# Causal attention by strips of 32 rows with masks by halves, and products without a reader in three waits of TensorE

## The diff under test

The scores of a batch become four products of 32 rows each (a strip: four heads of 8) with 512 columns of queries, so that `head_blocks` makes 512 columns for a batch and not 2048, and every batch has a tile of its own. Two strips make a half; VectorE masks half a batch (two banks, of six in rotation) at a time. The value products go one head at a time, into rows 32j to 32j+8 of one bank; ScalarE copies that bank, four transpositions turn it, and VectorE adds the heads of a batch to `x` and takes its statistics for `ln5` at once. The mask and the reduction of `pick` go. Two loads of an activation table are asked for earlier, by operations on one column. `wide_rest`, for the first expert, moves ahead of the last batches' additions. Products without a reader go to bank 7 at three places of TensorE's order: 14 after the output projection, 20 after V, 14 after the last transposition of the attention.

```diff
@@ -290,10 +290,8 @@
         t1r = view([B, D])
         xT1 = view([B * S])
         qT1 = view([B * S])
-        qbd = view([2, NH * S])
-        own = view([HG * S])
-        o1s = view([S])
-        pairmask = view([HG])
+        qbd = view([B, HG * S])
+        o1T = view([G * S])
         q_ms = view([2 * B * NH])
         q_rms = view([2 * B * NH])
         sT1 = maskT_f.rearrange("p (a n) -> p a n", a=2)
@@ -350,6 +348,7 @@
         cx2 = view([KT, D])
         q_one = orow.rearrange("p b d -> p (b d)")
         rec16 = sb("rec16", [P, NH])
+        ownmask = sb("ownmask", [P, HG])
         nmax = sb("nmax", [P, HG])
         qp1 = sb("qp1", [P, 2, HG * S], F32R)
         qp2 = sb("qp2", [P, 2, 2 * S], F32R)
@@ -467,9 +466,13 @@
 
         def head_blocks(eng, b):
 
-            return eng.tensor_tensor(qbd[:, b % 2, :].rearrange("p (h q) -> p h q", q=S),
-                                     bc(qT1[:, b * S:(b + 1) * S].unsqueeze(1), [P, NH, S]),
-                                     bc(headmask[:, :].unsqueeze(2), [P, NH, S]), ALU.mult)
+            return eng.tensor_tensor(qbd[:, b, :].rearrange("p (j q) -> p j q", q=S),
+                                     bc(qT1[:, b * S:(b + 1) * S].unsqueeze(1), [P, HG, S]),
+                                     bc(ownmask[:, :].unsqueeze(2), [P, HG, S]), ALU.mult)
+
+        def causal_banks(i):
+
+            return 2 + 2 * ((i + 1) % 3)
 
         def row_of(name):
             return T[name].rearrange("(a n) -> a n", a=1)
@@ -804,9 +807,6 @@
 
             pool.wait_ge(*at("q1_T"))
             for b in range(1, B):
-
-                if b >= 2:
-                    pool.wait_ge(*at("s1_ps", b - 1))
                 head_blocks(pool, b).then_inc(mark("qbd"), 1)
             rstd_of("ln5")
 
@@ -1000,6 +1000,7 @@
                     if b >= 1 and g == 0 and t == 0:
                         rows_out(b - 1)
             rows_out(B - 1)
+            act.activation(warm[:, 1:2], ones[:, 0:1], ACT.Sqrt)
             copy(oT[:, :], PS[:, 0, :], "xo_T_ps", 1, "xo_T")
 
 
@@ -1012,7 +1013,15 @@
             act.wait_ge(*at("rms_ms"))
             act.activation(q_rms[:, :], q_ms[:, :], ACT.Sqrt).then_inc(mark("rms_sd"), 1)
             copy(qT1[:, :], PS[:, 3, :], "q1_T_ps", 1, "q1_T")
-
+            act.activation(warm[:, 1:2], ones[:, 0:1], ACT.Exp)
+
+
+            def causal_copy(b):
+
+                act.wait_ge(*at("o1_ps", b + 1))
+                if b >= 1:
+                    act.wait_ge(*at("o1_T", b))
+                act.activation(o1T[:, :], PS[:, 0, :], ACT.Copy).then_inc(mark("o1_cp"), 1)
 
             def wide_parts(i, p):
 
@@ -1026,6 +1035,8 @@
                 act.activation(wide_hi[:, p % 2, :], wide1[:, p % 2, :], ACT.Copy).then_inc(mark("e1_hi"), 1)
 
             wide_parts(0, 0)
+            for b in range(B):
+                causal_copy(b)
             copy(xnT[:, :], PS[:, 0, :], "ln5_T_ps", 1, "ln5_T")
             act.wait_ge(*at("ln5_T"))
             act.activation(x5_hi, xnT[:, :], ACT.Copy).then_inc(mark("x5_hi"), 1)
@@ -1052,17 +1063,18 @@
             start(dve, "dve")
             ch = Chain(dve, sem("dve_chain"))
 
-            def layer_norm_stats(src, name):
-                for b in range(B):
-                    ins = dve.bn_stats(stats[:, b, :], src[:, b, :])
-                ch(ins)
+            def layer_norm_stats(src, name, stats_of=True):
+                if stats_of:
+                    for b in range(B):
+                        ins = dve.bn_stats(stats[:, b, :], src[:, b, :])
+                    ch(ins)
                 for b in range(B):
                     ins = dve.bn_aggr(mv[:, b, :], stats[:, b, :])
                 ch(ins)
                 dve.tensor_scalar(vpe[:, :], mv[:, :, 1], EPS, None, ALU.add).then_inc(mark(name + "_var"), 1)
 
-            def layer_norm(src, dst, name, beside=None):
-                layer_norm_stats(src, name)
+            def layer_norm(src, dst, name, beside=None, stats_of=True):
+                layer_norm_stats(src, name, stats_of)
                 if beside:
                     beside()
                 dve.wait_ge(*at(name + "_rstd"))
@@ -1488,6 +1500,8 @@
                         if n == PAIRS - 1:
                             q_max(V)
                     after_pair(U, t)
+            ch(dve.tensor_reduce(out=ownmask[:, :], in_=headmask[:, :].rearrange("p (g j) -> p j g", g=G),
+                                 axis=AX.X, op=ALU.add))
             rows_normed(B - 1)
             add_rows(1, BFC, "fc_ps")
 
@@ -1511,42 +1525,8 @@
                 dve.tensor_tensor(dst[:, :, :], dst[:, :, :], bc(rows[:, wrow:wrow + 1, :], [P, B, D]),
                                   ALU.mult).then_inc(mark(name), 1)
 
-            ch(dve.tensor_reduce(out=pairmask[:, :], in_=headmask[:, :].rearrange("p (g j) -> p j g", g=G),
-                                 axis=AX.X, op=ALU.add))
-
             dve.wait_ge(*at("q1_T"))
             head_blocks(dve, 0).then_inc(mark("qbd0"), 1)
-
-            def keep_causal(b):
-
-                dve.wait_ge(*at("s1_ps", b + 1))
-                if b >= 2:
-                    dve.wait_ge(*at("o1_ps", b - 1))
-                dve.tensor_tensor(sT1[:, b % 2, :].rearrange("p (h q) -> p h q", q=S),
-                                  PS[:, 4:8, :].rearrange("p a (h q) -> p (a h) q", q=S),
-                                  bc(causal[:, :].unsqueeze(1), [P, NH, S]), ALU.mult).then_inc(mark("s1"), 1)
-
-            def pick(b):
-
-                dve.wait_ge(*at("o1_ps", b + 1))
-                if b >= 1:
-                    dve.wait_ge(*at("o1_own", b))
-                ch(dve.tensor_tensor(own[:, :].rearrange("p (j q) -> p j q", j=HG),
-                                     PS[:, 1 + b % 2, :].rearrange("p (j q) -> p j q", j=HG),
-                                     bc(pairmask[:, :].unsqueeze(2), [P, HG, S]), ALU.mult))
-                if b >= 1:
-                    dve.wait_ge(*at("o1_T", b))
-                dve.tensor_reduce(out=o1s[:, :], in_=own[:, :].rearrange("p (j q) -> p q j", j=HG),
-                                  axis=AX.X, op=ALU.add).then_inc(mark("o1_own"), 1)
-
-            for b in range(B):
-                keep_causal(b)
-                if b >= 1:
-                    pick(b - 1)
-            pick(B - 1)
-            dve.wait_ge(*at("o1_T", B))
-            ch(dve.tensor_tensor(xs[:, :, :], xs[:, :, :], PS[:, 0, :].rearrange("p (b d) -> p b d", b=B), ALU.add))
-
 
             def wide_rest(i, p):
 
@@ -1557,7 +1537,38 @@
                 dve.tensor_tensor(wide_lo[:, p % 2, :], wide1[:, p % 2, :], wide_hi[:, p % 2, :].bitcast(F32),
                                   ALU.subtract).then_inc(mark("e1_lo"), 1)
 
-            layer_norm(xs, xn, "ln5", lambda: wide_rest(0, 0))
+            def keep_causal(b):
+
+                if b >= 2:
+                    dve.wait_ge(*at("o1_ps", b - 1))
+                for half in range(2):
+                    i = 2 * b + half
+                    k = causal_banks(i)
+                    dve.wait_ge(*at("s1_ps", i + 1))
+                    dve.tensor_tensor(sT1[:, b % 2, half * 8 * S:(half + 1) * 8 * S].rearrange("p (h q) -> p h q", q=S),
+                                      PS[:, k:k + 2, :].rearrange("p a (h q) -> p (a h) q", q=S),
+                                      bc(causal[:, :].unsqueeze(1), [P, 8, S]), ALU.mult).then_inc(mark("s1"), 1)
+
+            def add_heads(b):
+
+                dve.wait_ge(*at("o1_T", b + 1))
+                row = xs[:, b, :].rearrange("p (h d) -> p h d", d=HD)
+                dve.tensor_tensor(row, row, PS[:, 1, :].rearrange("p (h r) -> p h r", r=32)[:, :, 0:HD], ALU.add) \
+                    .then_inc(mark("o1_add"), 1)
+                dve.wait_ge(*at("o1_add", b + 1))
+                dve.bn_stats(stats[:, b, :], xs[:, b, :]).then_inc(mark("ln5_st"), 1)
+
+            for b in range(B):
+                keep_causal(b)
+                if b == B - 1:
+                    wide_rest(0, 0)
+                if b >= 1:
+                    add_heads(b - 1)
+            add_heads(B - 1)
+            dve.wait_ge(*at("ln5_st", B))
+
+
+            layer_norm(xs, xn, "ln5", stats_of=False)
             dve.wait_ge(*at("x5_hi"))
             dve.tensor_tensor(x5_lo, xnT[:, :], x5_hi.bitcast(F32), ALU.subtract).then_inc(mark("x5_lo"), 1)
             router_softmax("r1", rb1[:, :])
@@ -1594,6 +1605,11 @@
 
             def turn(dst, src, n=P):
                 return pe.transpose(dst, src, ident[0:n, 0:n])
+
+            def keep_busy(n):
+
+                for _ in range(n):
+                    mm(PS[:, 7, :], identb[:, :], maskT[:, 0:4, :])
 
             def turn_rows(src, bank, wait, done):
 
@@ -2089,6 +2105,7 @@
             for b in range(B):
                 ins = mm(PS[:, 1, b * D:(b + 1) * D], oT[:, b * S:(b + 1) * S], wT[:, WFC, :])
             ins.then_inc(mark("fc_ps"), 1)
+            keep_busy(14)
 
 
             turn_rows(xn, 0, "ln4", "ln4_T_ps")
```

(90 more changed lines are left out.)

## What the kernel has to compute

```python
def rms_norm_multihead(x, weight):
    normed = x * lax.rsqrt(mean(x * x, axis=-1, keepdims=True) + 1e-8)
    return normed * weight

def _L1_attn_ref(X, Wq, Wv, q_norm_w, v_norm_w):      # B, L, D = 4, 128, 128; 16 heads of 8
    K = X.reshape(B, L, H, d)
    Q = rms_norm_multihead((X @ Wq.T).reshape(B, L, H, d), q_norm_w)
    V = rms_norm_multihead((X @ Wv.T).reshape(B, L, H, d), v_norm_w)
    W = jnp.cumsum(jnp.einsum('blhd,blhe->blhde', K, V), axis=1)
    return jnp.einsum('blhd,blhde->blhe', Q, W).reshape(B, L, D)
...
x = x + _L1_xattn_ref(ctx_1024, ctx_1024, _layernorm(x), mask, W_fc, b_fc)
x = x + _L1_attn_ref(_layernorm(x), Wq, Wv, q_norm_w, v_norm_w)
x = x + _L1_ffn_ref(_layernorm(x), router_w, router_b, w1, w2)   # the best one of 8 experts
```

## Baseline

| what | value |
|---|---|
| timed runs, median (lowest to highest) | 774.54 us (773.47 to 774.72) |
| the profiled execution | 774.33 us |
| its span in the profile | 772.6 us |
| TensorE, VectorE, ScalarE, GpSimd busy | 87%, 67%, 52%, 17% of the span |
| from the output projection of the cross-attention to the first product of the experts | 627.51 to 691.00 us |

### Profiler output for the unedited kernel

How to read it: one execution, slowest core, us unless ns; L and a number is a source line. 1 busy time by engine, 2 the same in 40 slices (tenths; PEclk the granted TensorE clock), 3 DMA queues, 4 the chain that set the end, 5 groups by cost and what they waited for, 6 DMA issues and landing times.

```text
span 772.6 us, 19915 instructions
## 1 busy us (share of the span) xinstructions
PE 670.2 (87%) x7584; PEld 471.4 (61%) x7584; DVE 520.0 (67%) x1360; ACT 405.0 (52%) x1445; POOL 133.6 (17%) x178
## 2 busy tenths in 40 slices
PE   5799999999798964899569999999999953749997
PEld 4577777776576853799534555555555542238886
DVE  5677887878666365332468898898988525575554
ACT  2888888888444123444224666666666632023331
POOL 5223324243430022000010111121110001300000
PEclk9999999999999977699858999999999985969999
DMA  5200200204141030476220365454660050002200
GB/s 176 58 17 2 51 20 14 57 3 169 67 55 19 1 109 0 118 129 130 56 60 1 50 77 98 71 69 84 84 77 9 3 158 6 0 27 79 58 0 14
DMA packets 39389, 43.98 MB, mean 57 GB/s; under 512 B 7819, under 2 KB 33302, under 8 KB 37014
## 3 DMA queue, kind: packets, MB, share of 16 engines
q1 hardware_dynamic: 39318, 43.02, 26.6%
HBM read 25.71 MB, written 0.26 MB: 34 GB/s over the span
## 4 chain that ended last, share of the span: by engine, by line
PE 65%; DVE 14%; ACT 11%; issue 6%; POOL 1%; DMA 1%; POOLq 0%; ACTq 0%; DVEq 0%; SPq 0%
PE banks L1593 58%; ACT sb_maskT L841 8%; PE banks L1596 6%; DVE sb_arena L1131 3%; DVE sb_xn L1070 1%; POOL sb_rstd L670 1%; DVE sb_arena L1228 1%; DVE sb_kw L1140 1%; DVE sb_arena L470 1%; DVE sb_stats L1057 1%; DVE sb_qss L1210 1%; DMA sb_w<-in_L_xattn_w_in 1%; PE banks L1846 1%; DVE sb_a_all L1186 0%; DVE sb_xn L1435 0%
## 5 line engine op out<-in xcount | busy, mean ns | idle before, releaser
L995 ACT ACTIVATE sb_w<-banks 128x1024 f32<-128x1024 f32 x128 | 131.2, 1025 | 83.5 <-PE banks L1593 83.0
L1593 PE MATMUL banks<-sb_kp 128*128 128x512 f32 x576 | 156.5, 413 | 6.0 <-DVE sb_kp L1176 3.1
L841 ACT ACTIVATE sb_maskT<-banks 128x128 f32<-128x128 f32 x512 | 135.0, 336 | 11.9 <-PE banks L1593 7.6
L841 ACT ACTIVATION_READ_ACCUMULATOR sb_maskT<-banks 128x1 f32 x512 | 125.6, 269 | 0.0
L1593 PEld LDWEIGHTS banks<-sb_kp 128*128 128x128 f32 x576 | 104.9, 193 | 32.2 <-ACT sb_msq L844 3.7
L1593 PE MATMUL banks<-sb_arena 128*32 128x256 f32 (+5 forms) x2160 | 104.0, 306 | 21.2 <-DVE sb_arena L1131 8.0
L1593 PEld LDWEIGHTS banks<-sb_arena 128*32 128x32 f32 (+1 forms) x2160 | 73.1, 115 | 58.0 <-issue 29.7
L1435 DVE CUSTOM_DVE_ANT_0 sb_arena<-banks,sb_a_all 128x512 f32<-128x512 f32 x128 | 88.4, 691 | 24.2 <-PE banks L1593 24.1
L1435 DVE CUSTOM_DVE_ANT_0 sb_xn<-banks,sb_a_all 128x512 f32<-128x512 f32 x128 | 87.9, 687 | 0.0
L1593 PE MATMUL banks<-sb_w,sb_vaug 128*9 128x128 f32 x2048 | 80.4, 275 | 0.6 <-ACT sb_w L995 0.6
L1131 DVE TENSOR_TENSOR sb_arena<-sb_arena,sb_kw 128x1024 f32<-128x1024 f32 x64 | 75.6, 1222 | 1.9 <-DVE sb_kw L1140 0.7
(11 more groups left out here) (296 smaller groups left out, 1014.1 us busy)
## 6 DMA issues: line engine op xcount, KB each, us to landing
sb_kp<-sb_ctxT_hi SPq DMA_DIRECT2D x64, 128.0 KB, 4.3
sb_ctxT_hi<-in_ctx SPq DMA_DIRECT2D x16, 256.0 KB, 3.9
sb_arena<-in_ctx SPq DMA_DIRECT2D x16, 256.0 KB, 4.6
sb_w<-in_L_ffn_w SPq DMA_DIRECT2D x16, 256.0 KB, 4.4
sb_kp<-sb_ctxT_lo SPq DMA_DIRECT2D x32, 128.0 KB, 4.5
sb_w<-in_L_ffn_w SPq DMA_DIRECT2D x8, 512.0 KB, 3.5
sb_ctxT_lo<-in_mask_Bx1xSxS_ik SPq DMA_DIRECT2D x1, 1024.0 KB, 5.8
sb_mask_x<-in_mask_Bx1xSxS_ik SPq DMA_DIRECT2D x1, 1024.0 KB, 7.8
```

The lines of the kernel that those rows point to most:

```text
L841: act.activation(sq[:, j % 2, h * D:(h + 1) * D], PS[:, 1 + 2 * (j % 2) + h // 4, h % 4 * D:(h % 4 + 1) * D], ACT.Square, accum_out=ss[:, ...
L995: act.activation(pexp[:, t % 2, :], PS[:, 2 * (t % 2):2 * (t % 2) + 2, :] .rearrange("p a n -> p (a n)"), ACT.Exp, scale=float(D) ** -0.5) \
L1593: return pe.matmul(dst, lhsT, rhs, start=start, stop=stop, skip_group_check=True)
```

## Forecast, written ahead of the run

The prediction took one chain through all engines, without overlap, to bound the stage from 627.5 to 691 us. Savings of 3.1 + 3 + 3 + 11.4 + 0.9 + 3, about 24 us, gave 750.5 us, between 745.5 and 757.

## Timing with the edit

Change in run time: -3.0%.

The changed kernel took 749.39 us (median of four runs, 748.64 to 758.82) beside 774.63 us before (four runs, 773.47 to 776.29): a ratio of 0.9701, 95% interval 0.9622 to 0.9779. The interval is wide for one run of 758.82 us at a mean granted clock of 0.936, where the other three had 0.948 or 0.949. The profiled execution took 749.35 us, with a span of 747.6 us where it was 772.6.

What follows compares the result with a forecast made beforehand.

Steps and rivals of the forecast that it cites:

- the stage is one chain: From 627.5 to 691 us nothing overlaps: one chain runs through all engines, and every microsecond off it shortens the kernel.
- The wait for the layer norm and the roots: Before the attention: fillers bridge most of both waits; transpositions, Q and V save about 2.8 us, the early table load 0.3.
- The head block: First head block in the attention: a quarter of the columns needs 1.5 to 3.3 us, not 5.73, saving about 3.
- The first scores: Start of the attention: 5.13 us from a cold clock shrink to 1.5 or 2.5 with strips side by side, saving 3.
- Masks to statistics: First mask to the statistics' end: 26.9 us become 15.5, VectorE working 12.6 and TensorE keeping up, saving 11.4.
- GpSimd's root: Behind the attention's statistics: GpSimd's root falls from 1.91 to about 1.0 us, the wide remainder no longer beside it.
- Behind the attention: Last fillers keep the clock over the second layer norm: transpositions, router and first twelve expert products save about 3 us.
- The way to the other side: Strips one after another, fillers at half clock: TensorE 8.4 us a batch, fillers delaying 7 us, about 783 us; slower 0.02.

## Looking back

### Why the prediction was right

The prediction was 750.5 us, by a sum of about 24 us in six terms; measured were 749.39 us, and 25.0 us between the profiles. The way and the size were right, and so was the premise that the stage is one chain: the stages' differences add up to those 25.0 us. Some of the terms were not right, and it missed that two parts of the change need each other.

**The main cause** of the measured outcome is the attention in strips of 32 rows, at TensorE's full clock. From the copied transposed Q to the root of the second layer norm the kernel before took 38.1 us and the changed one 18.0 us: 20.1 of the 25.0 us. A batch takes 3.69 us where it took 6.15, when masks and scores took turns:

```profile
662.66 2.29 DVE L1525 TENSOR_TENSOR sb_maskT<-banks,sb_causal 128x2048 f32<-128x2048 f32 x1 [3.85 <-PE banks L1593]
665.10 3.67 PE L1593 MATMUL banks<-sb_arena 128*128 128x512 f32 x8 [1.48 <-DVE sb_maskT L1525]
668.81 2.29 DVE L1525 TENSOR_TENSOR sb_maskT<-banks,sb_causal 128x2048 f32<-128x2048 f32 x1 [2.17 <-PE banks L1593]
```

With the score products over all 128 rows (each score then sums four heads) and all else as changed, a batch took 5.06 us and the profile's span was 754.8 us, not 747.6. With strips, but four banks for the scores and not six, masks and scores took turns as before, 2.36 us of masks and 1.14 us of scores, and a batch still took 3.75 us. So it is the strips side by side that shorten the batch, to 3.7 us in either order of work; the six banks and the masks in halves are not needed for it. Another 5.1 of the 20.1 us is the head block, which with strips needs 512 columns for a batch and not 2048. How the 1.1 us between 6.15 us and the 5.06 us with whole rows divide among the banks, the halves and the mask and reduction that went was not isolated; nor were the early table loads and the earlier place of `wide_rest` run alone.

**What the fillers do** was seen only in part. The prediction gave them some 6 us, at Q and V and behind the attention, and took the strips' full clock for granted. Without any filler the changed kernel took 764.12 us, a ratio of 0.9831 to the kernel before in place of 0.9701: some 10 us of the gain were gone by the ratios, 15.2 us by the profiles' spans (762.8 and 747.6). Of those 15.2 us, 10.8 were lost inside the attention, which ran at a granted clock of 0.50 throughout, 6.89 us a batch. In the kernel before, the same fillers were worth 2.7 us (0.2% to 0.5%). In the two traces in which the strips met half clock two at a time, it did not come back before their last value products were done; the strips pay when the clock is already up, and the fillers bring it up in most runs.

Term by term:

- *The wait for the layer norm and the roots, 3.1 us forecast.* Transpositions, Q and V gave 2.2 and the roots and the transposed Q 0.8 us, as thought; but the clock had already fallen at 626.7 us, ahead of the first filler, so the output projection took 2.08 us in place of 1.16. Net 2.0 us.
- *The head block, 3 us forecast, 5.1 measured.* What was mis-sized was its new duration, forecast at 1.5 to 3.3 us: it took for granted that GpSimd's blocks would stretch VectorE's again. VectorE took 0.69 us. Before, GpSimd's block had started 0.02 us ahead of VectorE's and taken 3.61 us, and VectorE's, 5.73 us long, ended 2.14 us behind it. Now VectorE's started 0.04 us ahead, and it was the first of GpSimd's three blocks that took longer, 1.55 us where the others took 1.04. This reads as if whichever starts second waits; no run tested it.
- *The first scores, 3 us forecast, 4.0 measured*: the clock was up, the first two strips took 1.16 us to the first mask.
- *Masks to statistics, 11.4 us forecast, 11.0 measured.* The size held, its reason did not, so the near hit is partly luck: VectorE was to set the pace and TensorE to keep up. TensorE had no gap in a batch of 3.69 us, and VectorE waited 0.53 to 0.82 us for it. Of the 11.0 us, 9.06 were gained up to the start of the last batch's masks and 1.96 from there on. The narrow value products were as forecast or better: 1.06 us for 32, 33 ns each, where 39 had been read off products of like shape.
- *GpSimd's root, 0.9 us*: from 1.91 to 1.01 us, as forecast.
- *Behind the attention, 3 us forecast, 1.65 measured.* Transpositions and router gave 1.05 us, the experts 0.6 in place of some 2: the last fillers moved the fall of the clock instead of preventing it. It now falls at 667.7 us, in the first expert products, and is back at 671.1 us. With the last fillers alone left out, the two shorter of four runs took 752.2 us, about 1.5 us more by their ratio to the kernel before, which the runs' spread doesn't set clearly apart from nothing.

Two terms gave 3.1 us more than forecast and three gave some 2.9 less, so that the sum came out as near as it did is in part luck too.

The way to the other side, strips one after another and fillers at half clock (8.4 us a batch and 783 us, given without their sums), did not come about: two strips side by side took 1.13 us where two products of whole rows took 1.9, and the first 14 fillers, part of them at half clock, took 3.69 us and ended 1.1 us before the transpositions were due. What does threaten the gain is another thing, which the range did not cover: in one of four runs the changed kernel took 758.82 us at a lower clock. With the last fillers left out, two of four runs took 761 us, and the trace of one shows the clock falling as the attention starts and staying at 0.50 to its last value products. A pause of 1.5 us lies ahead of that fall, but the same pause stands in the changed kernel's own trace, in which the clock stayed up; what decides is open.

### What to carry to other kernels

Before splitting products over strips of the array, see what clock they will run at: the strips here paid when TensorE's clock was already up, and without that no advantage over whole rows was left. Test a filler together with the stage behind it, since alone it showed a fraction of its worth (2.7 of 10 us or more). And time such a kernel more than once: the clock stayed up through a pause of 1.5 us ahead of the attention in three traces and fell behind it in a fourth, and runs of one and the same kernel lay 9 us apart.

### What the runs showed of the hardware

- A busy TensorE can stay at half clock. In the changed kernel without fillers it was busy 5.00 of every 5.00 us from 650 to 665 us at a granted clock of 0.50 (the lower of its levels, 1.2 GHz), with scores by two strips at a time and value products of 8 columns; with scores over 128 rows and otherwise the same, it rose to 1.00 (2.4 GHz) some 4 us after the first scores. The Trainium skill (TensorE: Matmul & The Clock Gate, What's actually happening) says that the gate goes by how busy the engine has been recently; the trace doesn't bear this out if busy is what the profile calls busy.
- With four banks for the scores, and products of four strips issued at once, the clock fell at 648.2 us, in a wait of 2.52 us for the masks, and was back by 651.6 us, in the value products behind the next strips. Why it rose there and not with two strips at a time was not isolated and stays open.
- A clock can fall without a long wait. In the changed kernel it fell at 626.7 us, where the waits between TensorE's groups were 0.69 to 0.75 us each; before, at the same place with the same products, it did not, nor did it in two other traces of the changed form (the last fillers left out; whole rows), with waits of 0.69 to 0.74 us.
- Strips run side by side: at full clock eight records of 32 rows and 512 columns took 1.14 us, where eight of 128 rows took 3.67. The Trainium skill (TensorE: Matmul & The Clock Gate, Measured speedup vs the span model) gives 3.07 for four strips of this size; this is 3.2, and the two agree.
